# The high halves between the feed-forward's layers: a second gelu on ScalarE for every block, in place of casts on VectorE for half of them

**Profiler page.** The page is one execution under the profiler, slowest core; times in us unless marked ns, Lnnn a source line. Parts: engine busy times, 40 slices in busy tenths (PEclk is TensorE's granted clock), DMA queues, the critical chain, the costliest instruction groups (busy, mean ns, idle before and its releaser), DMA issues. The chain is left out here.

```text
span 2637.2 us, 54583 instructions
## 1 busy us (share of the span) xinstructions
PE 2194.1 (83%) x20464; PEld 1477.0 (56%) x20464; DVE 1833.2 (70%) x3841; ACT 1374.4 (52%) x2556; POOL 986.7 (37%) x930
## 2 busy tenths in 40 slices
PE   2988898988989889798897988979885099999933
PEld 1655565555656555565565655656553077777722
DVE  3667868778786877868779687786864456666623
ACT  2545555555555555555555555555553166666600
POOL 3223352533515335152352524525142534443444
PEclk9989898998989989899898998989996599999955
DMA  4000100001101011010110101100000344444378
GB/s 151 2 20 25 38 31 32 31 19 37 37 26 37 13 37 37 26 37 13 38 37 32 37 8 37 37 31 19 8 19 30 133 129 136 130 132 138 94 203 236
DMA packets 75013, 152.41 MB, mean 58 GB/s; under 512 B 9292, under 2 KB 50552, under 8 KB 71304
## 3 DMA queue, kind: packets, MB, share of 16 engines
q1 hardware_dynamic: 59720, 107.83, 13.2%
q0 software_dynamic: 15040, 41.11, 4.5%
HBM read 88.39 MB, written 60.51 MB: 56 GB/s over the span
## 5 line engine op out<-in xcount | busy, mean ns | idle before, releaser
L255 PE MATMUL bank<-x_h,wah 128*128 128x384 f16 x1056 | 369.1, 349 | 74.0 <-DVE x_l L859 73.8
L256 PE MATMUL bank<-x_l,wah 128*128 128x384 f16 x1056 | 369.6, 350 | 0.0
L257 PE MATMUL bank<-x_h,wal 128*128 128x384 f16 x1056 | 368.9, 349 | 0.0
L255 PE MATMUL bank<-hid_h,wah 128*128 128x384 f16 x768 | 261.8, 341 | 50.2 <-issue 46.0
L510 POOL TENSOR_TENSOR hid_l<-full,hid_h 128x384 f16<-128x384 f32 x192 | 188.9, 991 | 233.3 <-ACT hid_h L757 232.6
L256 PE MATMUL bank<-hid_l,wah 128*128 128x384 f16 x768 | 261.4, 340 | 0.0
L257 PE MATMUL bank<-hid_h,wal 128*128 128x384 f16 x768 | 261.0, 340 | 0.0
L1197 POOL DMA_INDIRECT chosen_rows<-ey,goes_to x156 | 155.5, 997 | 254.7 <-DVE eshare L1358 193.4
L755 ACT ACTIVATE full<-bank,col 128x384 f32<-128x384 f32 x384 | 216.8, 587 | 54.1 <-PE bank L257 50.2
L501 POOL TENSOR_TENSOR pat_l<-raw,pat_h 128x2304 f16<-128x2304 f32 x24 | 110.5, 4604 | 287.9 <-ACT pat_h L750 287.9
L763 ACT ACTIVATE full<-bank,col 128x384 f32<-128x384 f32 x144 | 83.2, 578 | 234.1 <-PE bank L257 234.1
(11 more groups left out here) (281 smaller groups left out, 6563.7 us busy)
## 6 DMA issues: line engine op xcount, KB each, us to landing
raw<-patches SPq DMA_DIRECT2D x24, 1152.0 KB, 5.1
xs<-sorted_rows SPq DMA_DIRECT2D x78, 258.0 KB, 2.8
yt<-chosen_rows SPq DMA_DIRECT2D x32, 576.0 KB, 5.2
residual_dram<-hin SPq DMA_DIRECT2D x24, 384.0 KB, 2.8
eres<-residual_dram SPq DMA_DIRECT2D x24, 384.0 KB
out<-ob SPq DMA_DIRECT2D x16, 289.0 KB, 5.1
staged<-layer_weights SPq DMA_DIRECT2D x6, 768.0 KB, 6.3
out<-ob SPq DMA_DIRECT2D x16, 288.0 KB, 4.6
```

What stands on the lines that cost most here:

```text
L255: pe.matmul(o, wh, xh, start=(k == 0), stop=False)
L256: pe.matmul(o, wh, xl, start=False, stop=False)
L257: mm = pe.matmul(o, wl, xh, start=False, stop=(k == len(terms) - 1))
```

**Starting point.**

| what | value |
|---|---|
| median time | 2637.43 us |
| the profiled execution's own time | 2639.15 us |
| span of the profile | 2637.2 us |
| busy over the span: TensorE / VectorE / ScalarE / GpSimd | 2194.1 / 1833.2 / 1374.4 / 986.7 us |
| busy from 200 to 1,900 us: TensorE / VectorE / ScalarE / GpSimd | 1518.17 / 1322.10 / 940.22 / 632.12 us |
| granted TensorE clock from 200 to 1,900 us | 0.93 of full speed |
| starts of successive 128x384 matmuls in one row of them | 905.20, 905.37, 905.53 us |

**Task.**

```python
def _ffn(x, w1, b1, w2, b2):                       # 256 -> 1024 -> 256
    h = gelu(einsum('bnd,hd->bnh', x, w1) + b1)
    return einsum('bnh,dh->bnd', h, w2) + b2

# tokenizer
h = layer_norm(patches @ conv_w + conv_b) + positions
identity = h
h = _ffn(h, ...)                                   # "up0", "down0"
h = _windowed_attention(h, ...)                    # 8 heads, windows of 64
h = h + identity
h = _ffn(h, ...) + h                               # "up1", "down1"
# then, with a class token put ahead of each image's tokens
h = h + mingru_two_layers(layernorm(h))            # "gru0", "gru1"
h = h + experts_top_2_of_6(layernorm(h))           # router in the same program part, experts after it
```

**Modification.** For every block, even or odd, ScalarE now writes gelu twice from the PSUM bank: float32 to `full` and float16 to `hid_h`. VectorE no longer casts for even blocks and only subtracts, after the same signal `up0_out` or `up1_out` that it waited for before, which now comes with the second gelu. The odd blocks' work on GpSimd is as it was. The signals `up0_hi` and `up1_hi` are gone.

```diff
 SIGNALS = {
...
-    ... "up0_out": MH, "up0_hi": MH // 2, "up0_lo": MH // 2, ...
+    ... "up0_out": MH, "up0_lo": MH // 2, ...
...
                                 a = act.activation(f, o[:, 0:N], ACT.Gelu_apprx_tanh, bias=bias(col, "ff1", m), scale=INV)
-                                if m % 2:
-                                    a = act.activation(hid_h[:, c, m, :], o[:, 0:N], ACT.Gelu_apprx_tanh, bias=bias(col, "ff1", m), scale=INV)
+                                a = act.activation(hid_h[:, c, m, :], o[:, 0:N], ACT.Gelu_apprx_tanh, bias=bias(col, "ff1", m), scale=INV)
                                 a.then_inc(S[stage + "_out"], 1)
...
                                 if m % 2 == 0:
                                     dve.wait_ge(S[stage + "_out"], at(stage + "_out", t, m))
-                                    split(kept(stage, t, m), hid_h[:, c, m, :], hid_l[:, c, m, :], stage + "_hi", stage + "_lo", t, m // 2)
+                                    dve.tensor_tensor(hid_l[:, c, m, :], kept(stage, t, m), hid_h[:, c, m, :], ALU.subtract
+                                                      ).then_inc(S[stage + "_lo"], 1)
```

More of the change, by code:

```diff
@@ L166 @@
     "raw_hi": 1, "raw_lo": 1, "conv_out": M, "var_out": 1, "inverse": 1, "rstd_out": 1,
-    "residual": M, "x0_hi": 1, "x0_lo": 1, "up0_out": MH, "up0_hi": MH // 2, "up0_lo": MH // 2, "up0_lo_odd": MH // 2, "down0_out": M,
+    "residual": M, "x0_hi": 1, "x0_lo": 1, "up0_out": MH, "up0_lo": MH // 2, "up0_lo_odd": MH // 2, "down0_out": M,
     "down0_hi": M, "down0_lo": M, "query_key_out": 2 * M, "q_hi": M, "q_lo": M, "k_hi": M, "k_lo": M, "v_hi": VALUES,
@@ L170 @@
     "prob_rec": QUADS, "prob_out": QUADS, "turn_hi": QUADS, "turn_out": QUADS, "mix_out": M, "mix_hi": M,
-    "mix_lo": M, "proj_out": M, "attended": M, "x1_hi": M, "x1_lo": M, "up1_out": MH, "up1_hi": MH // 2,
+    "mix_lo": M, "proj_out": M, "attended": M, "x1_hi": M, "x1_lo": M, "up1_out": MH,
     "up1_lo": MH // 2, "up1_lo_odd": MH // 2, "down1_out": M, "tokens_out": M,
```

**Forecast.** TensorE was taken to set the pace, its idle time being what could be won. A gain of 6 to 20 us less a loss of 0 to 10 gave about 7 us net: 2,630 us, between 2,603 and 2,653.

**Effect.** New time over old: 1.0108, so slower.

The changed kernel takes 2665.71 us, the median of 4 runs (2665.18 to 2667.57), against 2636.45 us before in the same comparison. The ratio is 1.0108, with a 95% interval from 1.0093 to 1.0123: 1.1% slower, about 29 us. The forecast was 2,630 us, with 2,653 us as the upper end of the range.

A forecast was written before the change was run, and what follows sets the result against it.

The forecast's parts named there:

- The gain comes from VectorE's queue: Token pipeline: VectorE's queue 110 us shorter, so x_l conversions start sooner and TensorE's 58.4 us wait shrinks by 6 to 20.
- An even block's own path hardly moves: Within an even block, a second gelu (0.47 us) replaces the cast (0.58 us) before the subtraction, so nothing is won.
- ScalarE catches up only outside the bursts: ScalarE's gelu bursts: 0.94 us a block against TensorE's 0.98, so recurrence gates come up to 1 us later; 0 to 10 lost.
- the rival: The slower case: ScalarE lags in bursts, TensorE waits about 0.8 us more in 24 steps; some 2,650 us, chance of slower 0.28.
- The strongest way to the other side: In the bursts banks and last low halves come late, outweighing the x_l gain; some 2,650 us, chance of slower 0.28.

**Why the prediction was wrong.**

**The main cause.** The change made the kernel 29 us slower (2665.71 against 2636.45 us) because six of the sixteen second gelus that it adds per pipeline step stand in two bursts of ScalarE's in-order queue that are on TensorE's path: ahead of the gates of the recurrence's second layer, and at the end of `up1`. With the casts put back for just these six blocks the kernel took 2622.17 us, 43.5 us less than the changed kernel. With the change made in just these six it took 2669.72 us, 33 us more than before. The other ten blocks are a gain of 14 us (2622.17 against 2635.83 us before).

**"The gain comes from VectorE's queue: the wait for `x_l` shrinks by a tenth to a third, 6 to 20 us."** This step failed. TensorE's wait for `x_l` went from 58.4 to 57.5 us between 400 and 2,000 us. It stays near that (62.8 against 65.3 us over a slightly longer stretch) even in a kernel in which the even blocks have neither a cast nor a second gelu. It was the largest wait with VectorE's name on it, and it was read as a backlog of casts. The traces show another one. Most of it, 50.8 of 65.3 us, stands ahead of `proj` of the first tile, and VectorE and GpSimd look like this there in the kernel before, with TensorE's row last:

```profile
933.95 4.78 POOL L501 TENSOR_TENSOR pat_l<-raw,pat_h 128x2304 f16<-128x2304 f32 x1 [22.15 <-ACT pat_h L750]
934.35 4.79 DVE L859 TENSOR_TENSOR k_l<-full,k_h 128x384 f16<-128x384 f32 x1
...
940.31 0.56 DVE L859 TENSOR_TENSOR x_l<-full,x_h 128x384 f16<-128x384 f32 x1
...
940.93 0.50 PE L255 MATMUL bank<-x_h,wah 128*128 128x384 f16 x1 [5.06 <-DVE x_l L859]
```

A subtraction that mostly takes VectorE 0.56 us takes 4.79 us beside GpSimd's subtraction of 128x2304, and `x_l` stands behind it in the queue. In each of eleven steps, before, after and in the kernel without these casts, one instruction of VectorE takes 4.4 to 4.9 us there. Moving casts away leaves this as it is. No run took GpSimd's subtraction out of the way.

A gain of the casts' removal exists, but it comes through other waits: in the kernel with ten casts gone, 6.7 us less ahead of `gru1`, 3.7 ahead of `router1` and 2.0 ahead of `mix` in ten steps. Its size (14 us net with ten casts gone, 19 us with neither cast nor second gelu for the even blocks) lies in the forecast's 6 to 20 us by luck, since those were a share of a wait that did not move.

**"An even block's own path hardly moves."** Right as far as the loss goes. From the start of its first gelu to the end of its subtraction an even block took 2.57 us before and 2.15 us after on average, and with all casts kept and one spare activation per even block, behind the block's signal and off its path, the kernel took 2668.07 us, as long as with the change. The last even block of the second tile's `up1`, at the end of the second burst, went the other way, from 1.65 to 2.20 us.

**"ScalarE catches up only outside the bursts, and the gates come up to 1 us later; 0 to 10 us lost."** The mechanism was right, and the first gate came 0.94 us later (5.39 against 4.45 us behind the rounding of the state). This is the term of the sum that was mis-sized: the second gelus in the bursts cost 33 us (these six blocks changed alone) to 43.5 us (these six put back), not 0 to 10. Up to 1 us per burst in two dozen bursts is over 20 us if TensorE waits for each, and no reason was given why it would not: ahead of `mean2`, which hangs on these gates, it waited 10.8 us more in ten steps. Two things were left out as well. The first is the second burst, the end of `up1`, which has `down1` right behind it: there TensorE waits 8.6 us more in ten steps, and with its four blocks cast again the kernel took 2636.08 us, 29.6 us less. The forecast had put it into the rival only. The second is the clock. The cost of a wait did not end with the wait, since TensorE's granted clock often fell to the 1.2 GHz level behind it. The 18 matmuls of `up0` behind `mean2` take 2.76 us at full clock and were slower than that in 9 of ten steps, against 2 before. Summed over the clock records between 100 and 1,960 us of the trace, the time at the low level grew from 286.7 to 317.4 us; at half speed that is an estimated 15 us of matmul work, half of the loss.

The Trainium skill, in "TensorE: Matmul & The Clock Gate", section "HAM oscillation — how this bites in real kernels", describes matmul kernels whose idle gaps bring the clock down again and again, so that each burst starts slow. The trace agrees in kind (0.58 of full speed on average in the four microseconds behind a wait of 2.53 us).

**"The strongest way to the other side: some 2,650 us."** The reason was that ScalarE cannot catch up in the bursts, so that banks and the last low halves come late and TensorE waits about 0.8 us more in each of 24 steps. The late low halves and the price of a wait were right: the two waits grew by 1.08 us (ahead of `mean2`) and 0.86 us (ahead of `down1`) per pipeline step, and there are twelve such steps with two places each. Banks were not late: in `up0` and `up1` TensorE waited no more than 1 us longer in ten steps. The time covers half of the loss, again without the clock. Averaged from 200 to 1,900 us ScalarE is busy 55% of the time before (940 of 1,700 us), which hides the bursts, in which its gelus run end to end.

The Trainium skill, in "Perfetto Trace Analysis", section "Optimizing Scalar/DVE Operations", says that moving some work to ScalarE may make sense when VectorE is saturated. Here VectorE was 78% busy, and the same move was a gain of 14 us for ten blocks and a loss for six. Place, not load, decided.

**What stays open.** What decides in which step the clock falls is not settled. With the cast back in the first burst alone the wait ahead of `mean2` shrank to mostly 1.6 us, and the matmuls behind it were still slow in 8 of ten steps. With the second place put back as well, at the same waits, they were slow in 2 of ten. In one step there TensorE waited 1.97 us and the clock stayed at full speed behind it, where in the kernel before it fell in the same step behind a wait of 1.30 us. The two places thus seem to act on each other through the clock, which may also be why the parts miss the exact sum by 10 us. No run held the clock fixed.

**What to carry to other kernels.**

When a wait names an engine, look at what that engine did just before: here the wait for `x_l` stood behind one instruction stretched to 4.79 us, and not behind the casts that were taken away. Before work is moved to an engine that is half idle, look at its timeline at the points where it works off a queue with something urgent at the end. An in-order engine's slack is worth nothing there, and each added instruction (0.47 us here) goes straight to whatever waits. Moving such work block by block can win where moving all of it loses: with ten of sixteen casts per step moved the kernel took 2622 us, with all sixteen 2666, with none 2636. Price a new wait of TensorE at more than its length, since the matmuls behind it may run at half clock.

**What the runs showed of the hardware.**

VectorE's cast of 128x384 from float32 to float16 takes 0.35 us alone, but its mean was 575 ns. These rows of VectorE and of GpSimd, before, show why:

```profile
1036.18 1.07 DVE L857 CAST hid_h<-full 128x384 f16<-128x384 f32 x1
...
1038.36 0.35 DVE L857 CAST hid_h<-full 128x384 f16<-128x384 f32 x1
...
1035.64 2.38 POOL L510 TENSOR_TENSOR hid_l<-full,hid_h 128x384 f16<-128x384 f32 x2 [4.27 <-ACT hid_h L757]
```

The cast that starts while GpSimd subtracts takes three times as long as the one that starts while GpSimd is idle. In the whole run the 61 of these casts with no arithmetic of GpSimd beside them took 0.33 to 0.37 us, the other 131 took 0.68 us on average and 1.14 at most. The Trainium skill says in "SBUF — State Buffer", section "SBUF: two separate sides", that an instruction of GpSimd and one of VectorE that needs both of its port pairs, or has two inputs in SBUF, exclude each other on a shared port pair, and that the one that starts first keeps it for the whole instruction. The trace agrees, also for VectorE's subtraction of two SBUF tiles, which took 4.79 us beside 4.78 us of GpSimd and mostly takes 0.56 us. With the casts gone GpSimd's subtractions also became shorter, 935 against 991 ns on average.

192 spare activations that read SBUF and write a tile nobody uses cost 32 us (2668.07 against 2635.83 us), although TensorE, VectorE and GpSimd had the same work as before.
